# Six accumulator banks shared out anew between maxima and scores: four and two instead of three and three

## The chip, the cores and the metric

The kernel runs on one core of a Trainium2 chip. The metric is the device time of one execution in microseconds (us). TensorE multiplies matrices and writes only to the accumulator memory, which has eight banks of 128 partitions by 512 f32. VectorE reduces and copies, ScalarE applies functions, GpSimd does small elementwise steps, and SyncE issues most DMAs. The engines run side by side, each in the order of its own instructions, and wait for one another on semaphores.

## The reference

The input `x` has 2048 tokens of 256 numbers, the context 1601 rows of 192. Four steps follow, each added to x: cross attention with 16 heads of 16, a mixture of experts with one shared expert weight, cross attention again with other weights, and eight experts of 512 chosen tokens each. The change touches only the two attentions:

```python
q = (x @ q_w + q_b)          # 16 heads of 16
k, v = ...                   # from the 1601 context rows
attn = softmax(einsum('bhnd,bhmd->bhnm', q * hd ** -0.5, k), axis=-1)
out = einsum('bhnm,bhmd->bhnd', attn, v)
return out @ proj_w + proj_b
```

The softmax runs over all 1601 context rows, so each of 2048 x 16 rows of scores needs its maximum before its exponentials.

## The kernel before

Each layer's attention is cut into 16 units: four blocks of 512 tokens (`QB`), and in each four groups of four heads (`G`). A unit goes over 13 tiles of context rows (`kt`, 12 of 128 and one of 65). For one tile and one of its four heads j, TensorE multiplies the scores of 128 context rows by 512 tokens (`score`, L692), ScalarE takes their exponentials (`probabilities`, L1075), and TensorE weighs the values with them (`weigh`, L708, eight instructions for the four heads, called W below).

The maxima of a group are found one unit ahead. TensorE multiplies the same scores once more, turned, in 64 items of 128 tokens by 401 context rows (`max_item`, L667; 4 heads x 4 blocks of 128 tokens x 4 chunks), VectorE reduces each to a column (L1274) and joins the chunks of a round (L1279), GpSimd splits the result in three bf16 parts (L515 to L519), TensorE turns them (`turn_max`, L678), and ScalarE writes them as three more rows of the queries (`max_rows`, L1062), so that the next unit's scores come with the maximum subtracted.

The order on each engine is written out by hand and has no scheduler. Within tile kt TensorE does score 0, items, score 1, items, W of tile kt-1, items, score 2, items, score 3, items; the table `ITEMS` says how many items stand at each of the five places (for most tiles one at each, (1, 1, 1, 1, 1); for tiles 6 and 7 none at the last, with two at the first place of tiles 7 and 8). So between two W there are as a rule five items M and four scores S: M S2 M S3 M S0 M S1 M, where S2 and S3 belong to the tile begun before the first W. Behind tile 1 the attention's result is turned (`turn_attn`), behind tiles 10 and 11 and after tile 0's W maxima are turned. In three units of each layer queries of the next block are projected behind tiles 4 and 6 (`prep`), in three others the output is turned and projected behind tiles 4, 5, 6 and 8 (`post`). The last unit of each layer has no items: S0 S1 S2 W S3. Twelve of the 16 units lie in a loop of three turns of four. The first unit's 64 items stand before all of this, alone.

Each ring of banks has a count that makes TensorE wait until the reader of the bank's last contents is done: items on `s_mx` from VectorE, scores on `s_exp` from ScalarE. Of eight banks, 0 to 2 are for items, 3 to 5 for scores, 6 for W and 7 for the rest. In `bank_of` the second number is how far back the bank's last user is:

```python
return ((0, 1, 2, 1)[n] if n < 4 else (n - 4) % 3), {3: 2, 4: 4, 5: 2, 6: 4}.get(n, 3)
```

Of the kernel before, what the change touches and what calls it, by code (L numbers as in the profile page):

```python
# [5 lines left out]
ALU = mybir.AluOpType  # L6
ACT = mybir.ActivationFunctionType
AX = mybir.AxisListType
# [5 lines left out]
P = 128  # L14
# [37 lines left out]
def build_two_layers(nc, x, ctx_768, L0_xattn_q_w, L0_xattn_q_b, L0_xattn_kv_w, L0_xattn_kv_b,  # L52
# [8 lines left out]
    NC = C // P  # L61
# [4 lines left out]
    QB = N // 512  # L66
    G = H // 4
    KB = [(n, min(512, M - n)) for n in range(0, M, 512)]
    MC = -(-M // 4)
    MSTART = [min(n * (MC - 1), M - MC) for n in range(4)]  # L70
    assert MSTART[3] + MC == M and all(b - a <= MC for a, b in zip(MSTART, MSTART[1:]))
    SCALE = HD ** -0.5
# [19 lines left out]
    ROUND_OF = [0, 0, 1, 2]  # L92
    NR = len(ROUNDS)

    def bank_of(n):


        return ((0, 1, 2, 1)[n] if n < 4 else (n - 4) % 3), {3: 2, 4: 4, 5: 2, 6: 4}.get(n, 3)


    VTILES = [(0, 6), (4, 9)]
# [10 lines left out]
    with ExitStack() as ctx:  # L112
        def sb(name, shape, dt=F32):
            return ctx.enter_context(nc.sbuf_tensor(name, shape, dt))
# [4 lines left out]
        ps = ctx.enter_context(nc.psum_tensor("ps", [P, 8, 512], F32))  # L119
        MISC = 7  # L120
        PVB = 6
        SCB = 3


        xs = sb("x_resident", [P, NT, C])
# [24 lines left out]
        otok = sb("attn_tokens", [P, 4, C])  # L150
        oT = sb("attn_normed_T", [P, NC, 512])
        rden = sb("denominators", [P, 4, 4])
        mpart = sb("max_of_chunks", [P, NR, 8, 4])
        mwork = sb("max_work", [P, NR, 3, 8])
        mparts = sb("max_parts", [P, NR, 8, 3], BF16)
        st = sb("ln_stats", [P, NT, 6])
# [435 lines left out]
        def _(pe):  # L592
# [64 lines left out]
            def max_item(qb, g, n):  # L657

                j, t, chunk = n // 16, n // 4 % 4, n % 4
                h = 4 * g + j  # L660
                bank, ago = bank_of(n)
                mx_free.next()
                if mx_free.turn is not None or mx_free.n > ago:
                    pe.wait_ge(s_mx, mx_free.now() - ago)
                q0 = (qb & 1) * (H * 512) + h * 512 + t * P
                m0 = MSTART[chunk]
                ins = pe.matmul(ps[:, bank, 0:MC], Qs[0:MAXROW, bass.ds(q0, P)], ks[0:MAXROW, h, m0:m0 + MC],  # L667
                                start=True, stop=True)
                ins.then_inc(s_mxmm, 1)
# [15 lines left out]
            def score(qb, g, kt, j):  # L685
                r = rows(kt)
                h = 4 * g + j
                bank, ago = bank_of(4 * kt + j)
                sc_free.next()
                if sc_free.turn is not None or sc_free.n > ago:  # L690
                    pe.wait_ge(s_exp, sc_free.now() - ago)
                pe.matmul(ps[0:r, SCB + bank, :], ks[0:ROWS, h, kt * P:kt * P + r],  # L692
                          Qs[0:ROWS, bass.ds((qb & 1) * (H * 512) + h * 512, 512)],
                          start=True, stop=True).then_inc(s_sc, 1)
# [105 lines left out]
            def attention(layer):  # L800
                if layer == 0:
                    key_block(0, 6)
                    key_block(0, 7)
                pe.wait_ge(s_kt, NC * len(KB) * (layer + 1))
                for kt in range(*VTILES[layer]):
                    value_tile(layer, kt)
                pe.wait_ge(s_qt, qt_seen.now())
                turn_tokens(1)
                pe.wait_ge(s_v, KT * layer + VTILES[layer][1])
                turn_tokens(2)  # L810
                turn_tokens(3)
                pe.wait_ge(s_xT, 16 * layer + 8)
                pe.wait_ge(s_kstack[0], 96 * (layer + 1))
                pe.wait_ge(s_qstack, stack_seen.next(96))

                for n in range(64):
                    max_item(0, 0, n)
                    if n % 4 == 0 and n // 4 + VTILES[layer][1] < KT:
                        value_tile(layer, n // 4 + VTILES[layer][1])
                    if n == 44:  # L820
                        turn_max(0)
                    if n == 60:
                        turn_max(1)
                pe.wait_ge(s_v, KT * (layer + 1))
                pe.wait_ge(s_const, 3)
                pe.wait_ge(s_krows, 16 * (layer + 1))
                pe.wait_ge(s_kstack[1], 96 * (layer + 1))
                unit(0, 0, 0, nxt=(0, 1), first=True)
                with pe.Fori(0, QB - 1) as it:
                    turns = Turns(it, QB - 1, [  # L830
                        (norm_seen, 4), (qt_seen, NC), (xa_seen, 2), (mrow_seen, 16), (oTc_seen, 2), (mx_free, 256),
                        (mp_seen, 4 * NR), (sc_free, 52 * 4), (exp_seen, 52 * 4), (osb_seen, 4), (osbT_seen, 4), (stack_seen, 96)])
                    unit(1, it, 1, nxt=(it, 2), prep=it + 1)
                    unit(2, it, 2, nxt=(it, 3))
                    unit(3, it, 3, nxt=(it + 1, 0))
                    unit(4, it + 1, 0, nxt=(it + 1, 1), post=True)
                    turns.close()
                unit(1, QB - 1, 1, nxt=(QB - 1, 2))
                unit(2, QB - 1, 2, nxt=(QB - 1, 3))
                unit(3, QB - 1, 3)  # L840
                weigh(G - 1, KT - 1, (KT * 4 - 1) % 2)

                if layer == 0:
                    key_block(1, 0)
                turn_attn()
                if layer == 0:
                    key_block(1, 1)
                turn_back(0)
                turn_back(1)
                project_out(0)  # L850
                project_out(1)
                if layer == 0:
                    for n in range(2, 7):
                        key_block(1, n)
                    take_misc()
                    key_block(1, 7)
# [138 lines left out]
        def _(act):  # L995
# [72 lines left out]
            def probabilities(kt, j, par):  # L1068
                r = rows(kt)
                act.wait_ge(s_sc, sc_seen.next())  # L1070
                if j == 0:
                    pv_free.next()
                    if pv_free.waits():
                        act.wait_ge(s_pv, pv_free.now())
                act.activation(probs[0:r, par, j, :], ps[0:r, SCB + bank_of(4 * kt + j)[0], :], ACT.Exp, scale=SCALE).then_inc(s_exp, 1)  # L1075

            o2 = Count()

# [116 lines left out]
        def _(dve):  # L1195
# [70 lines left out]
            def max_item(n):  # L1266
                r = ROUND_OF[n // 16]
                first, k = 16 * ROUNDS[r][0], 4 * ROUNDS[r][1]
                if n == first:
                    mp_free.next()  # L1270
                    if mp_free.waits():
                        dve.wait_ge(s_mp, mp_free.now())
                dve.wait_ge(s_mxmm, mxmm.next())
                dve.tensor_reduce(mpart[:, r, (n - first) // 4, n % 4:n % 4 + 1], ps[:, bank_of(n)[0], 0:MC],  # L1274
                                  AX.X, ALU.max).then_inc(s_mx, 1)
                own_mx.next()
                if n == first + 4 * k - 1:
                    dve.wait_ge(s_mx, own_mx.now())
                    dve.tensor_reduce(mwork[:, r, 0, 0:k], mpart[:, r, 0:k, :], AX.X, ALU.max).then_inc(s_mm, 1)  # L1279
# [44 lines left out]
            def attention(layer):  # L1324
                stats(4, NT)
                variance(4, NT)
                inverse(4, NT)
                normed(4, NT)
                for n in range(64):
                    max_item(n)  # L1330
                unit(layer, 0, 0, nxt=True, first=True)
                dve.wait_ge(s_xb, layer + 1)
                with dve.Fori(0, QB - 1) as it:
                    turns = Turns(it, QB - 1, [(mine, 4), (qh, NC), (qp_free, NC), (mxmm, 256), (own_mx, 256), (mp_free, 4 * NR),
                                               (pv_seen, 52), (oTmm, 4), (pj, 2)])
                    unit(layer, it, 1, nxt=True, prep=True)
                    unit(layer, it, 2, nxt=True)
                    unit(layer, it, 3, nxt=True)
                    unit(layer, it, 0, nxt=True, post=it)
                    turns.close()  # L1340
                unit(layer, QB - 1, 1, nxt=True)
                unit(layer, QB - 1, 2, nxt=True)
                dve.wait_ge(s_xa, 2 * (QB - 1) + 2 * QB * layer)
                unit(layer, QB - 1, 3, early=True)
                copy_attn()
                if layer == 0:
                    dve.wait_ge(s_qparts, NC * QB)
                    rest_k(1, 0)
                divide(G - 1)
                if layer == 0:  # L1350
                    rest_k(1, 1)
                add_attn(QB - 1, 0)
                add_attn(QB - 1, 1)
                dve.wait_ge(s_xa, 2 * QB * (layer + 1))
                stats(3 * NT // 4, NT)
                variance()
# [216 lines left out]
```

## Time and profile before

| | us |
|---|---|
| median of 3 runs | 1920.6 |
| lowest and highest | 1920.12, 1921.44 |
| span of the profiled execution | 1921.9 |
| TensorE matmuls busy | 1738.1 (90%) |
| VectorE busy | 1295.1 (67%) |
| ScalarE busy | 1098.1 (57%) |
| GpSimd busy | 246.9 (13%) |

The profiled execution has its own time, the span of 1921.9 us from its first to its last recorded instruction; the three unprofiled runs lie 0.5 to 1.8 us under it. Busy time is the union of the instructions' durations on an engine. A matmul's recorded duration is longer than the time until the next one can start, because matmuls overlap; the rows of single instructions therefore have to be read by their starts.

### The profile page before, as it was taken

The page shows a single profiled execution, that of the slowest core. Times are in us where ns is not written, and L with a number is a line of the kernel's source. Part 1 is how long each engine was busy: PE and PEld are TensorE (multiplying, and loading weights), DVE is VectorE, ACT ScalarE, POOL GpSimd, SP SyncE. Part 2 cuts the span into 40 slices and gives each one's busy share as a digit, 9 for nine tenths or more (in the row PEclk, how much of TensorE's full clock was granted, in tenths as well). Part 3 has the DMA queues.
Part 4 walks back from the last instruction along what each step waited for, and adds up shares of the span by engine and source line. Part 5 has one row for each costly group of instructions (what it writes and reads, how often), then busy time and mean ns, then how long its engine had stood idle before and what let it go on. Part 6 is the DMA issues. An engine that isn't in the chain of part 4 may idle for free.

```text
span 1921.9 us, 32629 instructions
## 1 busy us (share of the span) xinstructions
PE 1738.1 (90%) x9388; PEld 728.3 (38%) x9388; DVE 1295.1 (67%) x2879; ACT 1098.1 (57%) x2058; POOL 246.9 (13%) x641
## 2 busy tenths in 40 slices
PE   6599999999999999846999999999999995399997
PEld 4323333333333332423333333333333323266765
DVE  5388886888688885435888868887888844612211
ACT  4147775777677777412477767776777782022221
POOL 3031000100010000100310001001000000124332
PEclk8579998999999999966799989999999997599999
DMA  8900300300030000373012003000300005025341
GB/s 181 138 1 17 34 2 3 50 2 1 3 50 1 1 1 1 61 108 49 1 27 24 2 3 51 2 1 19 34 2 2 1 1 197 22 66 128 75 126 22
DMA packets 52880, 72.58 MB, mean 38 GB/s; under 512 B 4106, under 2 KB 44689, under 8 KB 52562
## 3 DMA queue, kind: packets, MB, share of 16 engines
q1 hardware_dynamic: 46552, 61.90, 17.0%
q0 software_dynamic: 6144, 8.39, 2.5%
q8 instruction: 95, 1.56, 0.3%
q14 instruction: 89, 0.73, 0.1%
HBM read 50.62 MB, written 19.66 MB: 37 GB/s over the span
## 4 chain that ended last, share of the span: by engine, by line
PE 85%; DMA 6%; DVE 3%; ACT 3%; issue 2%; POOL 1%; SPq 1%; ACTq 0%; POOLq 0%; DVEq 0%
PE ps L708 22%; PE ps L667 22%; PE ps L692 20%; PE ps L970 6%; PE ps L989 6%; PE ps L678 2%; PE ps L733 2%; PE ps L650 2%; DMA query_stack<-q_parts_scratch 1%; DMA w_out<-in_L_xattn_Wo_dram 1%; DMA k_parts_scratch<-key_stack 1%; DMA q_parts_scratch<-parts 1%; ACT probs_or_tokens L1075 1%; PE ps L619 1%; PE ps L718 1%
## 5 line engine op out<-in xcount | busy, mean ns | idle before, releaser
L1274 DVE TENSOR_REDUCE max_of_chunks<-ps 128x1 f32<-128x401 f32 x2048 | 1047.3, 568 | 261.9 <-PE ps L667 251.2
L1075 ACT ACTIVATE probs_or_tokens<-ps 128x512 f32<-128x512 f32 (+1 forms) x1664 | 881.2, 598 | 327.3 <-PE ps L692 315.9
L667 PE MATMUL ps<-key_stack,query_stack 96*128 96x401 bf16 x2048 | 679.5, 353 | 31.4 <-DMA query_stack<-q_parts_scratch 30.0
L692 PE MATMUL ps<-query_stack,key_stack 99*128 (+2 forms) x1664 | 616.7, 386 | 24.2 <-issue 11.0
L708 PE MATMUL ps<-probs_or_tokens,values_and_ones 128*32 128x512 f32 (+1 forms) x3328 | 452.9, 612 | 2.7 <-ACT probs_or_tokens L1075 1.4
L667 PEld LDWEIGHTS ps<-key_stack,query_stack 96*128 (+1 forms) x2048 | 199.6, 99 | 552.2 <-DVE max_of_chunks L1274 308.4
L692 PEld LDWEIGHTS ps<-query_stack,key_stack 99*128 99x128 bf16 (+1 forms) x1664 | 164.4, 100 | 207.3 <-ACT probs_or_tokens L1075 50.8
L515 POOL TENSOR_TENSOR max_parts<-zero_column,max_work 128x4 bf16<-128x4 f32 (+1 forms) x96 | 19.9, 208 | 1041.7 <-DVE max_work L1279 1041.7
L970 PE MATMUL ps<-query_stack,key_stack 128*128 128x512 f32 x256 | 115.8, 607 | 0.7 <-ACT query_stack L1185 0.7
L989 PE MATMUL ps<-key_stack 128*128 128x256 f32 x512 | 113.5, 380 | 0.0
L708 PEld LDWEIGHTS ps<-probs_or_tokens,values_and_ones 128*32 128x32 f32 (+1 forms) x3328 | 66.1, 108 | 122.2 <-issue 67.3
L1190 ACT ACTIVATE key_stack<-ps,bias_columns 128x512 f32<-128x512 f32 x64 | 44.0, 687 | 119.0 <-PE ps L970 119.0
L1062 ACT ACTIVATE query_stack<-ps 3x512 bf16 (+1 forms) x128 | 72.1, 586 | 69.3 <-PE ps L678 67.8
L989 PEld LDWEIGHTS ps<-key_stack 128*128 128x128 f32 x512 | 96.2, 190 | 13.4 <-issue 1.0
L1539 DVE TENSOR_TENSOR query_stack<-ps,query_stack 128x256 f32<-128x256 f32 x32 | 13.6, 425 | 118.4 <-PE ps L989 118.4
L970 PEld LDWEIGHTS ps<-query_stack,key_stack 128*128 128x128 f32 x256 | 49.2, 194 | 57.9 <-issue 56.5
L578 POOL DMA_INDIRECT out_dram<-query_stack,slot_tokens x32 | 50.3, 1572 | 153.0 <-DVE query_stack L1543 153.0
L1185 ACT ACTIVATE query_stack<-ps 128x512 f32<-128x512 f32 x16 | 8.8, 595 | 103.3 <-PE ps L957 103.3
L1512 DVE TENSOR_SCALAR values_and_ones<-iota_row,values_and_ones 128x128 bf16<-128x128 bf16 x128 | 22.4, 258 | 49.9 <-PE ps L942 49.9
L1286 DVE COPY attn_T<-ps 128x512 f32<-128x512 f32 x32 | 21.8, 682 | 49.4 <-PE ps L708 49.4
L650 PE MATMUL ps<-x_normed_T,w_query 128*128 (+1 forms) x64 | 33.9, 662 | 22.0 <-DMA w_out<-in_L_xattn_Wo_dram 21.2
L500 POOL TENSOR_TENSOR parts<-rest_of_high_part,parts 128x512 bf16<-128x512 f32 x16 | 18.4, 1154 | 253.0 <-ACT parts L1054 253.0
(164 smaller groups left out, 907.5 us busy)
## 6 DMA issues: line engine op xcount, KB each, us to landing
key_stack<-in_L_ffn_W_dram SPq DMA_DIRECT2D x16, 1024.0 KB, 9.6
query_stack<-q_parts_scratch SPq DMA_DIRECT2D x48, 256.0 KB, 9.4
key_stack<-k_parts_scratch SPq DMA_DIRECT2D x24, 400.2 KB, 13.6
q_parts_scratch<-parts SPq DMA_DIRECT2D x24, 256.0 KB, 2.4
k_parts_scratch<-key_stack SPq DMA_DIRECT2D x4, 1200.8 KB, 10.4
x_resident<-in_x_dram SPq DMA_DIRECT2D x1, 2048.0 KB, 10.6
normed_tokens_scratch<-probs_or_tokens SPq DMA_DIRECT2D x4, 512.0 KB, 9.3
out_dram<-x_resident SPq DMA_DIRECT2D x1, 2048.0 KB, 11.8
```

Source lines behind the costliest of these rows:

```text
L578: pool.indirect_dma_start(out=out_rows, out_offset=bass.IndirectOffsetOnAxis(ap=ids[:, e, a:a + 1], axis=0), in_=og[s][:, a, :], in_offset ...
L650: ins = pe.matmul(ps[:, bank, :], wq[:, kc, c * P:(c + 1) * P], xT[:, kc, bass.ds(qb * 512, 512)], start=(kc == 0), stop=(kc == NC - 1))
L667: ins = pe.matmul(ps[:, bank, 0:MC], Qs[0:MAXROW, bass.ds(q0, P)], ks[0:MAXROW, h, m0:m0 + MC], start=True, stop=True)
L678: ins = pe.transpose(rowsT[:, n * P:(n + 1) * P], mparts[:, r, n, :], identb[:, :])
L692: pe.matmul(ps[0:r, SCB + bank, :], ks[0:ROWS, h, kt * P:kt * P + r], Qs[0:ROWS, bass.ds((qb & 1) * (H * 512) + h * 512, 512)], start=True ...
L708: ins = pe.matmul(ps[32 * j:32 * j + 32, PVB, :], vs[0:r, kt, 4 * g + j, :], probs[0:r, par, j, :], start=(kt == 0), stop=(kt == KT - 1), ...
L970: ins = pe.matmul(ps[:, 4 + n % 4, :], w1[s][:, kc, f * P:(f + 1) * P], xgT[:, kc, :], start=(kc == 0), stop=(kc == NC - 1))
L989: ins = pe.matmul(ps[:, a, 0:C], hid[:, f, a * P:(a + 1) * P], w2[s][:, f, :], start=(f == 0), stop=(f == NF - 1))
L1062: act.activation(Qs[MAXROW:ROWS, bass.ds(h0, 512)], ps[MAXROW:ROWS, MISC, :].bitcast(BF16)[:, j * 512:(j + 1) * 512], ACT.Copy).then_inc(s ...
L1075: act.activation(probs[0:r, par, j, :], ps[0:r, SCB + bank_of(4 * kt + j)[0], :], ACT.Exp, scale=SCALE).then_inc(s_exp, 1)
L1190: act.activation(hid[:, f, :], ps[:, 4 + (e * NF + f) % 4, :], ACT.Gelu, bias=b1c[:, e, f:f + 1]).then_inc(s_hid, 1)
L1274: dve.tensor_reduce(mpart[:, r, (n - first) // 4, n % 4:n % 4 + 1], ps[:, bank_of(n)[0], 0:MC], AX.X, ALU.max).then_inc(s_mx, 1)
```

## The change

Banks 0 to 3 now hold items, as two slots of two, and banks 4 and 5 hold scores in a ring of two. TensorE waits before the first item of a pair until the slot's pair before last has been reduced; the second item does not wait. VectorE reduces both banks of a pair with one instruction over 2 x 401 numbers, for half as many partial maxima. A score waits for the exponential of the score two before it, where it was three before it as a rule. Nothing else moves: the order of matmuls on TensorE, the exponentials on ScalarE and all DMAs are as before.

```diff
-    def bank_of(n):
-        return ((0, 1, 2, 1)[n] if n < 4 else (n - 4) % 3), {3: 2, 4: 4, 5: 2, 6: 4}.get(n, 3)
+    def max_bank(n):
+        return n % 4
+    def score_bank(n):
+        return n % 2
...
-        SCB = 3
+        SCB = 4
...
-        mpart = sb("max_of_chunks", [P, NR, 8, 4])
+        mpart = sb("max_of_chunks", [P, NR, 8, 2])
...
-                bank, ago = bank_of(n)
-                mx_free.next()
-                if mx_free.turn is not None or mx_free.n > ago:
-                    pe.wait_ge(s_mx, mx_free.now() - ago)
+                bank = max_bank(n)
+                if n % 2 == 0:
+                    mx_free.next()
+                    if mx_free.turn is not None or mx_free.n > 2:
+                        pe.wait_ge(s_mx, mx_free.now() - 2)
...
-                bank, ago = bank_of(4 * kt + j)
+                bank = score_bank(4 * kt + j)
                 sc_free.next()
-                if sc_free.turn is not None or sc_free.n > ago:
-                    pe.wait_ge(s_exp, sc_free.now() - ago)
+                if sc_free.turn is not None or sc_free.n > 2:
+                    pe.wait_ge(s_exp, sc_free.now() - 2)
...
-                dve.wait_ge(s_mxmm, mxmm.next())
-                dve.tensor_reduce(mpart[:, r, (n - first) // 4, n % 4:n % 4 + 1], ps[:, bank_of(n)[0], 0:MC],
-                                  AX.X, ALU.max).then_inc(s_mx, 1)
+                if n % 2 == 0:
+                    return
+                dve.wait_ge(s_mxmm, mxmm.next(2))
+                bank = max_bank(n - 1)
+                dve.tensor_reduce(mpart[:, r, (n - first) // 4, n % 4 // 2:n % 4 // 2 + 1], ps[:, bank:bank + 2, 0:MC],
+                                  AX.XY, ALU.max).then_inc(s_mx, 1)
```

The first place is TensorE in the first unit of layer 0, from one W to the next, in tiles 4 and 5; L667 is an item, L692 a score, L708 a W. Before:

```order
L708 MATMUL ps<-probs_or_tokens,values_and_ones 32x512 x3
L667 MATMUL ps<-key_stack,query_stack 128x401 [waits max_reduced]
L692 MATMUL ps<-query_stack,key_stack 128x512 [waits probs_ready]
L667 MATMUL ps<-key_stack,query_stack 128x401 [waits max_reduced]
L692 MATMUL ps<-query_stack,key_stack 128x512 [waits probs_ready]
L667 MATMUL ps<-key_stack,query_stack 128x401 [waits max_reduced]
L692 MATMUL ps<-query_stack,key_stack 128x512 [waits probs_ready]
L667 MATMUL ps<-key_stack,query_stack 128x401 [waits max_reduced]
L692 MATMUL ps<-query_stack,key_stack 128x512 [waits probs_ready]
L667 MATMUL ps<-key_stack,query_stack 128x401 [waits max_reduced]
L708 MATMUL ps<-probs_or_tokens,values_and_ones 32x512 [waits probs_ready]
```

And of the changed kernel, where the lines are L670, L695 and L711:

```order
L711 MATMUL ps<-probs_or_tokens,values_and_ones 32x512 x3
L670 MATMUL ps<-key_stack,query_stack 128x401
L695 MATMUL ps<-query_stack,key_stack 128x512 [waits probs_ready]
L670 MATMUL ps<-key_stack,query_stack 128x401 [waits max_reduced]
L695 MATMUL ps<-query_stack,key_stack 128x512 [waits probs_ready]
L670 MATMUL ps<-key_stack,query_stack 128x401
L695 MATMUL ps<-query_stack,key_stack 128x512 [waits probs_ready]
L670 MATMUL ps<-key_stack,query_stack 128x401 [waits max_reduced]
L695 MATMUL ps<-query_stack,key_stack 128x512 [waits probs_ready]
L670 MATMUL ps<-key_stack,query_stack 128x401
L711 MATMUL ps<-probs_or_tokens,values_and_ones 32x512 [waits probs_ready]
```

No matmul moved. Every second item lost its wait, and all four scores kept theirs, but each now names the exponential of one score later. The second place is VectorE in tile 2 of the first unit in the loop, before it divides the attention by its sums. Before:

```order
L1273 REGISTER_ALU
L1274 TENSOR_REDUCE max_of_chunks<-ps 128x1 [waits max_scores_multiplied]
L1289 ISA
L1291 RECIPROCAL denominators<-ps 128x16 [waits attn_transposed]
L1201 REGISTER_ALU
L1292 TENSOR_TENSOR attn_tokens<-ps,denominators 128x4x64 [waits vector_steps]
L1273 REGISTER_ALU
```

And of the changed kernel:

```order
L1278 REGISTER_ALU
L1280 TENSOR_REDUCE max_of_chunks<-ps 128x1 [waits max_scores_multiplied]
L1295 ISA
L1297 RECIPROCAL denominators<-ps 128x16 [waits attn_transposed]
L1204 REGISTER_ALU
L1298 TENSOR_TENSOR attn_tokens<-ps,denominators 128x4x64 [waits vector_steps]
L1278 REGISTER_ALU
```

The steps around the division stand as they did; the reduction ahead of it is now that of two items.

## Rows read from the trace of the kernel before

**Rows 1.** The page: span, busy time, and TensorE's granted clock in 40 slices

```profile
span 1921.9 us, 32629 instructions
PE 1738.1 (90%) x9388; PEld 728.3 (38%) x9388; DVE 1295.1 (67%) x2879; ACT 1098.1 (57%) x2058; POOL 246.9 (13%) x641
...
PEclk8579998999999999966799989999999997599999
```

**Rows 2.** The chain that ended last, starts of W: start, us, what

```profile
422.02 1.00 PE ps L708 x8
...
424.99 0.99 PE ps L708 x8
427.82 1.00 PE ps L708 x8
```

**Rows 3.** Timeline of one tile: start, us, engine, line, operation, operands, idle time before

```profile
425.91 0.34 PE L667 MATMUL ps<-key_stack,query_stack 96*128 96x401 bf16 x1
426.10 0.38 PE L692 MATMUL ps<-query_stack,key_stack 99*128 x1
...
426.51 2.07 ACT L1075 ACTIVATE probs_or_tokens<-ps 128x512 f32<-128x512 f32 x4 [0.90 <-PE ps L692]
...
427.10 0.33 PE L667 MATMUL ps<-key_stack,query_stack 96*128 96x401 bf16 x1
...
427.27 0.38 PE L692 MATMUL ps<-query_stack,key_stack 99*128 x1
...
427.49 0.33 PE L667 MATMUL ps<-key_stack,query_stack 96*128 96x401 bf16 x1
...
427.75 1.07 PE L708 MATMUL ps<-probs_or_tokens,values_and_ones 128*32 128x512 f32 x8
...
428.75 0.34 PE L667 MATMUL ps<-key_stack,query_stack 96*128 96x401 bf16 x1
```

**Rows 4.** Groups of instructions: count, busy us, mean ns, idle before, releaser

```profile
L1274 DVE TENSOR_REDUCE max_of_chunks<-ps 128x1 f32<-128x401 f32 x2048 | 1047.3, 568 | 261.9 <-PE ps L667 251.2
L1075 ACT ACTIVATE probs_or_tokens<-ps 128x512 f32<-128x512 f32 (+1 forms) x1664 | 881.2, 598 | 327.3 <-PE ps L692 315.9
...
L1448 DVE TENSOR_SCALAR_CACHE_REDUCE values_and_ones<-values_and_ones,threshold_bits 128x2048 bf16<-128x2048 f32 x8 | 18.8, 2346 | 9.3 <-ACT values_and_ones L1181 9.0
```

**Rows 5.** Waits in the whole span: engine, line, released by, us, times, longest

```profile
PEld ps L667 <- DVE max_of_chunks L1274: 308.4, 503, 1.1
```

**Rows 6.** Timeline, tile 0 to 1: a score that waits for an exponential

```profile
414.25 2.34 ACT L1075 ACTIVATE probs_or_tokens<-ps 128x512 f32<-128x512 f32 x4
...
414.45 0.38 PE L692 MATMUL ps<-query_stack,key_stack 99*128 x1 [0.28 <-ACT query_stack L1062]
...
415.51 0.10 PEld L692 LDWEIGHTS ps<-query_stack,key_stack 99*128 99x128 bf16 x1 [0.40 <-ACT probs_or_tokens L1075]
```

**Rows 7.** Timeline, tile 12 to 0 of the next unit

```profile
411.02 1.56 ACT L1075 ACTIVATE probs_or_tokens<-ps 65x512 f32<-65x512 f32 x3 [0.28 <-PE ps L692]
...
411.74 0.38 PE L692 MATMUL ps<-query_stack,key_stack 99*128 x1
```

**Rows 8.** Timeline, one tile of layer 0's last unit, without items

```profile
757.61 1.07 PE L708 MATMUL ps<-probs_or_tokens,values_and_ones 128*32 128x512 f32 x8
...
758.61 0.82 PE L692 MATMUL ps<-query_stack,key_stack 99*128 99x512 bf16 x3
759.03 2.06 ACT L1075 ACTIVATE probs_or_tokens<-ps 128x512 f32<-128x512 f32 x4 [0.33 <-PE ps L692]
...
759.69 0.39 PE L692 MATMUL ps<-query_stack,key_stack 99*128 99x512 bf16 x1 [0.26 <-ACT probs_or_tokens L1075]
...
760.01 1.07 PE L708 MATMUL ps<-probs_or_tokens,values_and_ones 128*32 128x512 f32 x8
```

**Rows 9.** Stretches: length, busy us of PE, PEld, DVE, ACT, POOL, granted clock

```profile
745.00:748.30 3.30, 2.35 (x17) 0.61 (x17) 0.69 (x1) 2.79 (x7) 0.73 (x4) 1.00 0.01 2
748.30:752.00 3.70, 3.70 (x15) 1.04 (x16) 0.00 (x0) 1.80 (x4) 0.00 (x0) 0.54 0.02 4
```

More of the change, by code:

```diff
@@ L830, in attention @@
                     turns = Turns(it, QB - 1, [
-                        (norm_seen, 4), (qt_seen, NC), (xa_seen, 2), (mrow_seen, 16), (oTc_seen, 2), (mx_free, 256),
+                        (norm_seen, 4), (qt_seen, NC), (xa_seen, 2), (mrow_seen, 16), (oTc_seen, 2), (mx_free, 128),
                         (mp_seen, 4 * NR), (sc_free, 52 * 4), (exp_seen, 52 * 4), (osb_seen, 4), (osbT_seen, 4), (stack_seen, 96)])
@@ L1074, in probabilities @@
                         act.wait_ge(s_pv, pv_free.now())
-                act.activation(probs[0:r, par, j, :], ps[0:r, SCB + bank_of(4 * kt + j)[0], :], ACT.Exp, scale=SCALE).then_inc(s_exp, 1)
+                act.activation(probs[0:r, par, j, :], ps[0:r, SCB + score_bank(4 * kt + j), :], ACT.Exp, scale=SCALE).then_inc(s_exp, 1)
             o2 = Count()
@@ L1333, in attention @@
                 with dve.Fori(0, QB - 1) as it:
-                    turns = Turns(it, QB - 1, [(mine, 4), (qh, NC), (qp_free, NC), (mxmm, 256), (own_mx, 256), (mp_free, 4 * NR),
+                    turns = Turns(it, QB - 1, [(mine, 4), (qh, NC), (qp_free, NC), (mxmm, 256), (own_mx, 128), (mp_free, 4 * NR),
                                                (pv_seen, 52), (oTmm, 4), (pj, 2)])
```

## The prediction

> **What bounds the kernel now.** I read the page first: TensorE is busy for 90% of the span, VectorE for 67%, and the granted clock is nearly full over most slices [rows 1]. That alone does not say whether TensorE waits. The chain that ended last does: in the attention it is an unbroken row of TensorE's pieces, and W starts every 2.83 us (424.99 to 427.82) [rows 2]. The timeline of one such tile shows why [rows 3]. I call its start W = 0. The starts of TensorE follow one another by what it needs itself: W takes 1.00 until the first item (427.75 to 428.75), an item 0.19 until the score after W (425.91 to 426.10) and 0.17 elsewhere (427.10 to 427.27), a score 0.22 until the next item (427.27 to 427.49), the last item 0.26 until W (427.49 to 427.75). Added up: 1.00 + 0.19 + 4 x 0.22 + 3 x 0.17 + 0.26 = 2.84. Nothing is left for a wait: TensorE is the bound, and every wait that is added on it is paid in full.
>
> VectorE's waits look like the opposite: the weight loads of items are put down to VectorE for 308.4 us in 503 waits [rows 5]. But these loads run beside the W in front of them; their idle time is mostly the length of W. VectorE itself stands idle 261.9 us in front of its reductions [rows 4]. It is rarely the one waited for; where it divides, one tile takes 2.97 instead of 2.84 (422.02 to 424.99) [rows 2].
>
> **The scores' ring of two.** What has to be known is how long a score's bank stays taken. From rows 3: score 2 starts at 426.10, its exponential at 426.51, 0.41 later. Four exponentials in a row take 2.07 with 0.598 each [rows 3, 4], so they follow at (2.07 - 0.598) / 3 = 0.49. Score to exponential's end: 0.41 + 0.60 = 1.01. What follows the end: in the last unit score 2 waits for the exponential of the score three before it, S3; that starts at 759.03, ends at 759.63, and the score goes at 759.69 [rows 8], 0.06 more. The one ordinary place where a score already waits like this agrees: S3 at 414.45, its exponential 0.41 later until 415.46, the score at 415.51 [rows 6]. So a score may follow 1.07 after the score two before it, and the one behind it 1.07 + 0.49 = 1.56 after the same score, since exponentials queue.
>
> Now the tile again, from W = 0: item 1.00; S2 1.19; item 1.41; S3 1.58; item 1.80; S0 could go at 1.97, but its bank is S2's: 1.19 + 1.07 = 2.26. Item 2.48. S1 could go at 2.65, but its bank is S3's: 1.19 + 1.56 = 2.75. Item 2.97, W 3.23. S2 and S3 of the next round come after W and find their banks long free (the exponentials of S0 and S1 end at 3.27 and 3.76, and S2 comes at 4.42). The tile goes from 2.84 to 3.23: **0.39 us a tile**, of which 0.29 is S0's wait and 0.10 S1's. Queued behind each are all later matmuls, W too. Where two items stand between S0 and S1 and none before S0 (from tile 6 to 7 and 7 to 8), S1 comes 1.07 + 0.22 + 0.34 = 1.63 after S2 and the tile grows by 0.46.
>
> Which tiles pay this? Those in which nothing else stands between S3 and S0. Behind tile 1 and behind tiles 10 and 11 TensorE turns things, which covers the wait but for 0.03; from tile 0 to 1 the score waited already [rows 6]. From 12 to 0, S0 may go when the exponential that starts at 411.02 is done, at 411.68; two items and S1 follow at 412.24, where S1 now starts at 411.74 [rows 7]: 0.50. The tile with the division pays 0.26, from 2.97 to 3.23. A unit: 5 x 0.39 + 0.26 + 2 x 0.46 + 0.50 + 0.06 = 3.69.
>
> Of a layer's 16 units, eight are such: 29.5. The first has no division: 3.8. Three with queries projected behind tiles 4 and 6 save 0.39 and 0.46 there: 3 x 2.84 = 8.5. Three with the output behind tiles 4, 5, 6 and 8 save 1.63: 3 x 2.06 = 6.2, less 0.50 for each of two turns of the loop, where TensorE stops between tile 12 and tile 0 anyway: 5.2. The last unit has no items. Now W starts every 2.40; S3 at 1.00, its exponential from 1.42 to 2.02, S2 at 2.08 [rows 8]. With two banks S0 goes at 1.22, S1 only when S3's exponential is done, 2.08, and S2 when S0's is done: that starts behind S3's at 1.91, ends at 2.51, so S2 goes at 2.57 and W 0.32 later at 2.89. Eleven tiles at 0.49 and some 0.3 at its start: 5.7. The layer: 29.5 + 3.8 + 8.5 + 5.2 + 5.7 = 52.7, two layers **105.4 us**.
>
> **The maxima's pairs.** No reduction of 802 numbers is in the trace. From 401 numbers in 0.568 to 2048 in 2.346 by another of VectorE's passes that ends in one column [rows 4] is 1.08 ns a number, which gives 1.00 for a pair; below it can't be less than the 0.57 of one, above I take two apart, 1.14, and use 1.00. five items a tile are 2.5 pairs, 2.5 us of 3.23. The tightest place is the item between S0 and S1 (2.48 after W) when the pair in its slot was ended by the item at 1.00: ready 0.37 later as an item takes 0.34 to its end [rows 3], reduced at 2.37, freed at 2.43. It fits, and even 0.10 more would be hidden, since S1 behind it waits until 2.75 for its own reason. With the pair at 1.14 it would be at the edge. The division, which now costs 0.13 on the path, meets a VectorE with 0.7 us to spare a tile. In the first unit's 64 items alone VectorE takes 1047.3 / 2048 = 0.51 an item now and 0.50 in pairs [rows 4], under 1 us a layer; two slots, in which no second item overtakes, may cost as much. I take nothing. Fewer waits of items save TensorE nothing where they had been met. The last pair of a group is joined 0.4 later, under the W that now comes 0.5 later: nothing.
>
> By the Trainium skill (VectorE: DVE Perf Modes, Rules for kernel authors) operations on VectorE should be made fewer rather than their semaphores. By the rows it does shorten VectorE's work a little: 2 x 0.51 busy against 1.00, 0.02 us a pair, 20 us over 1024 pairs. Were that the path, the kernel would end 20 under the time before; VectorE is not what is waited for, so the sum takes none of it. By that rule the end comes nearer to the first rival's.
>
> Sum against the profiled execution: 1921.9 + 105.4 = 2027.3; the median lies 1.3 under the span, so **2026**.
>
> **The rivals.** *Faster, VectorE frees the path.* Were the 308.4 us of rows 5 real waits, pairs would remove many. What can be seen of them: 0.13 in the tile with the division, in 28 units, and up to 1 us of each layer's first items: 1920.6 - 4 - 2 = 1915. It decides only if a score is not held, that is if S0 and S1 went at 1.97 and 2.36 although the exponentials of S2 and S3 end at 2.20 and 2.69; against it stands the score at 415.51 [rows 6]. 3 in 100.
>
> *Only S0's wait counts.* If the exponential let its bank go 0.06 earlier than rows 8 say and S1's share were hidden, 0.30 x 230 tiles and 0.4 x 22 in the last units: 78, so 1999. The ring holds, less of it shows. 12 in 100.
>
> *The clock falls.* In 745.0 to 748.3 TensorE was busy for 2.35 of 3.30 us at full clock, and in the 3.7 us behind it the clock was 0.54, the lower level of 1.2 GHz for nearly all of it [rows 9]. The changed tile leaves TensorE idle for at most 0.39 of 3.23, far less than that; the last unit's tile 0.5 of 2.89. One such fall in each of 32 units costs about 1.9 us, half of 3.7: 60 on top, 2086. By the Trainium skill (TensorE: Matmul & The Clock Gate, A second HAM failure mode) short idle gaps of TensorE between groups of matmuls, from cycling through banks, made the clock swing in another kernel; this speaks against the change. Here the last unit's tiles with a gap in each ran with W as fast as elsewhere (1.07 both) [rows 3, 8]. 6 in 100.
>
> *A pair costs far more.* Above 3.23 / 2.5 = 1.29 us VectorE becomes the bound; at 1.45 a tile would take 3.63 instead of 3.23, with 30 units of 13 tiles 156 on top: 2180. No row speaks for it. 2 in 100. *Nothing changes* needs the gains of the first rival to fit the losses: 1 in 100. The rest, 76 in 100, is the forecast.
>
> **How the numbers follow.** The forecast's own range: 8 x 9 + 9 + 3 x 7 + 13 + 11 = 126 tiles of a layer pay, 252 in all; 0.07 off in each is 18 us, and the terms of the last unit and the first are unsure by 5. That is 2003 to 2049. To hold 8 in 10 it reaches towards the case with S0's wait alone and a few falls of the clock: **1990 to 2056**. The measurement tells about 0.2%, 4 us, from no change: faster 0.03, same 0.01, slower 0.96.
>
> **What the profile of the changed kernel would show.** W starts 3.23 apart in ordinary tiles, 3.30 from tile 6 to 8, and still some 3.27 behind the tiles with turning; 2.89 in the last unit. Scores (L695) get about 100 us of waits put down to exponentials where they had few. VectorE's reductions: 1024 of about 1.00 us, busy in all near 980. TensorE's gap in front of S0 is 0.29, in front of S1 0.10. TensorE's clock stays full between the same places. I would be wrong if W stayed at 2.84, if items rather than scores were held, or if W took 1.9 us in many tiles.

## The result, and the profile after

The changed kernel takes 2039.85 us (median of four runs, 2038.23 to 2040.46), the kernel before 1920.36 beside it (1919.81 to 1921.44). The ratio is 1.062, with a 95% interval of 1.0605 to 1.0635: 119.5 us slower. The profiled executions differ by 2036.3 - 1921.9 = 114.4 us. The profiled run of the changed kernel took 2038.23 in all, 1.9 more than its span, and it was the fastest of the four; the profiled execution of before, with a span above all its unprofiled times, was among its slowest: by the same 1.9 it took about 1923.8. The 5 us between 114.4 and 119.5 are that scatter.

The page of the changed kernel, beside [rows 1] and [rows 4]: span, busy times, granted clock, and the two groups that empty the banks.

```profile
span 2036.3 us, 30141 instructions
PE 1792.2 (88%) x9388; PEld 707.4 (35%) x9388; DVE 1244.3 (61%) x1855; ACT 1127.1 (55%) x2058; POOL 246.8 (12%) x641
...
PEclk8579998999899999976799999998999998589999
...
L1280 DVE TENSOR_REDUCE max_of_chunks<-ps 128x1 f32<-128x802 f32 x1024 | 996.9, 990 | 415.9 <-PE ps L670 404.8
L1078 ACT ACTIVATE probs_or_tokens<-ps 128x512 f32<-128x512 f32 (+1 forms) x1664 | 910.0, 594 | 404.7 <-PE ps L695 379.4
```

VectorE has half as many reductions, 0.990 us each, and 50 us less to do in all. It is idle 415.9 us in front of them instead of 261.9. Nothing came of what it saved. TensorE's clock is what it was, a mean of 0.924 in both.

The chain that ended last, starts of W in the middle of the first layer, beside [rows 2]:

```profile
447.37 0.99 PE ps L711 x8
...
450.61 0.99 PE ps L711 x8
...
453.84 0.99 PE ps L711 x8
...
457.07 0.99 PE ps L711 x8
```

W takes 0.99 as before and starts every 3.23 us instead of 2.84. The timeline of the third of these tiles, beside [rows 3] (the timeline gives W's own start; the chain's piece begins 0.07 later, at the recorded end of the item before it):

```profile
453.77 1.07 PE L711 MATMUL ps<-probs_or_tokens,values_and_ones 128*32 128x512 f32 x8
...
454.94 0.38 PE L695 MATMUL ps<-query_stack,key_stack 99*128 x1
...
455.34 0.38 PE L695 MATMUL ps<-query_stack,key_stack 99*128 x1
...
455.36 2.24 ACT L1078 ACTIVATE probs_or_tokens<-ps 128x512 f32<-128x512 f32 x4 [0.99 <-PE ps L695]
455.54 2.07 DVE L1280 TENSOR_REDUCE max_of_chunks<-ps 128x1 f32<-128x802 f32 x2 [0.67 <-PE ps L670]
455.56 0.33 PE L670 MATMUL ps<-key_stack,query_stack 96*128 96x401 bf16 x1
456.01 0.10 PEld L695 LDWEIGHTS ps<-query_stack,key_stack 99*128 99x128 bf16 x1 [0.57 <-ACT probs_or_tokens L1078]
...
456.50 0.10 PEld L695 LDWEIGHTS ps<-query_stack,key_stack 99*128 99x128 bf16 x1 [0.38 <-ACT probs_or_tokens L1078]
...
457.00 1.06 PE L711 MATMUL ps<-probs_or_tokens,values_and_ones 128*32 128x512 f32 x8
```

From W = 453.77: S2 at 1.17, S3 at 1.57, S0 at 2.24, S1 at 2.73, W at 3.23. Both waits name the exponential. S0 comes 1.07 after S2, the time that a bank stays taken by [rows 3] and [rows 8]. Between the item at 455.56 and S0 stand 0.45 us, where an item needs 0.17.

What each interval between two W costs can be read off the two chains side by side, since both show all 416 W. In the first layer, from first to last W, 658.9 became 712.2; in the second 652.5 became 711.4.

### The profile page after: what moved, and what is told of

Its sections match the earlier page's. It is cut to its first block, busy times and chain, and to the rows that moved or that the text cites. A ratio compares the mean times of both kernels' runs of the same rounds, so it can differ in the third digit from the quotient of the medians.

```text
span 2036.3 us, 30141 instructions
## 1 busy us (share of the span) xinstructions
PE 1792.2 (88%) x9388; PEld 707.4 (35%) x9388; DVE 1244.3 (61%) x1855; ACT 1127.1 (55%) x2058; POOL 246.8 (12%) x641
## 4 chain that ended last, share of the span: by engine, by line
PE 75%; ACT 9%; DMA 5%; DVE 4%; issue 4%; POOL 1%; SPq 1%; ACTq 0%; POOLq 0%; DVEq 0%
PE ps L711 21%; PE ps L695 19%; PE ps L670 16%; ACT probs_or_tokens L1078 8%; PE ps L973 6%; PE ps L992 5%; PE ps L681 2%; DVE max_of_chunks L1280 2%; PE ps L652 2%; PE ps L736 2%; DMA query_stack<-q_parts_scratch 1%; DMA w_out<-in_L_xattn_Wo_dram 1%; DMA k_parts_scratch<-key_stack 1%; DMA q_parts_scratch<-parts 1%; PE ps L621 1%
## 5 line engine op out<-in xcount | busy, mean ns | idle before, releaser
L1280 DVE TENSOR_REDUCE max_of_chunks<-ps 128x1 f32<-128x802 f32 x1024 | 996.9, 990 | 415.9 <-PE ps L670 404.8
L1078 ACT ACTIVATE probs_or_tokens<-ps 128x512 f32<-128x512 f32 (+1 forms) x1664 | 910.0, 594 | 404.7 <-PE ps L695 379.4
L670 PE MATMUL ps<-key_stack,query_stack 96*128 96x401 bf16 x2048 | 677.5, 354 | 38.5 <-DMA query_stack<-q_parts_scratch 28.2
L695 PE MATMUL ps<-query_stack,key_stack 99*128 (+2 forms) x1664 | 639.2, 390 | 81.4 <-ACT probs_or_tokens L1078 40.3
L711 PE MATMUL ps<-probs_or_tokens,values_and_ones 128*32 128x512 f32 (+1 forms) x3328 | 453.5, 616 | 1.4 <-ACT probs_or_tokens L1078 1.4
L670 PEld LDWEIGHTS ps<-key_stack,query_stack 96*128 (+1 forms) x2048 | 195.3, 100 | 492.4 <-issue 281.5
L695 PEld LDWEIGHTS ps<-query_stack,key_stack 99*128 99x128 bf16 (+1 forms) x1664 | 163.8, 99 | 388.9 <-ACT probs_or_tokens L1078 258.7
L973 PE MATMUL ps<-query_stack,key_stack 128*128 128x512 f32 x256 | 114.4, 602 | 0.7 <-ACT query_stack L1188 0.7
L711 PEld LDWEIGHTS ps<-probs_or_tokens,values_and_ones 128*32 128x32 f32 (+1 forms) x3328 | 66.2, 109 | 138.5 <-issue 121.6
```

The source lines that it names most:

```text
L711: ins = pe.matmul(ps[32 * j:32 * j + 32, PVB, :], vs[0:r, kt, 4 * g + j, :], probs[0:r, par, j, :], start=(kt == 0), stop=(kt == KT - 1), ...
L973: ins = pe.matmul(ps[:, 4 + n % 4, :], w1[s][:, kc, f * P:(f + 1) * P], xgT[:, kc, :], start=(kc == 0), stop=(kc == NC - 1))
L1078: act.activation(probs[0:r, par, j, :], ps[0:r, SCB + score_bank(4 * kt + j), :], ACT.Exp, scale=SCALE).then_inc(s_exp, 1)
L1280: dve.tensor_reduce(mpart[:, r, (n - first) // 4, n % 4 // 2:n % 4 // 2 + 1], ps[:, bank:bank + 2, 0:MC], AX.XY, ALU.max).then_inc(s_mx, 1)
```

## The experiments

Kernels of one group ran on the same chip beside the kernel before. For the first group (experiments 1 to 4) it took 1921.76 us, for the second (5 to 8) 1919.78.

**1. The scores' ring alone.** Items stay in three banks and are reduced one by one.

```diff
-                bank, ago = bank_of(4 * kt + j)
+                bank, ago = (4 * kt + j) % 2, 2
```

> The kernel before with one part of the change alone: scores in a ring of two banks (a score waits for the exponential of the score two before it); items stay in three banks and are reduced one by one. Theory (the scores' ring is the cause): W starts 3.23 us apart in ordinary tiles and 2.89 in the last unit, as in the changed kernel, and the kernel takes 2030 us, within 4, since only the first unit's items escape the pairs. Rival (the pairs or their slots of two cause it): tiles stay at 2.84 and the time at 1921 to 1925.

Measured: 2035.42 us, ratio 1.060 (1.058 to 1.0623); span 2033.1. The chain of this kernel, starts of W:

```profile
407.48 0.99 PE ps L708 x8
...
410.71 0.99 PE ps L708 x8
...
414.01 1.00 PE ps L708 x8
```

3.23 in ordinary tiles, 3.30 from tile 6 to 7, and 2.89 in the last unit. From first to last W the layers take 712.6 and 711.1, as in the whole change. The loss is that of the scores' ring; the pairs are not needed for it. The total is 1.4 above the interval that I gave; its span is 111 us above that of before.

**2. Four banks for items, but no pairs.** The changed kernel with one reduction an item. On TensorE's side:

```diff
-                if n % 2 == 0:
-                    mx_free.next()
-                    if mx_free.turn is not None or mx_free.n > 2:
-                        pe.wait_ge(s_mx, mx_free.now() - 2)
+                mx_free.next()
+                if mx_free.turn is not None or mx_free.n > 4:
+                    pe.wait_ge(s_mx, mx_free.now() - 4)
```

> The changed kernel with its items in a ring of four single banks, each reduced by an instruction of its own as before; scores in two banks. Theory: tiles stay at 3.23; what is given back is only the first units' items, so 2030 us, within 4, equal to the kernel with three banks for items and two for scores. Rival (the pair's late release holds TensorE in the tiles): tiles fall to 3.1 or less and the time under 2000. Second rival (pairs save VectorE time that counts): slower than 2044.

Measured: 2021.84 us, ratio 1.053 (1.0503 to 1.0556). Tiles stay at 3.23, so both rivals fall. But 18 us under the changed kernel is more than I allowed: 2021.84 lies 4 below the lowest time of my range. Its layers take 713.9 and 710.4 from first to last W, no less; all of the gain lies ahead of each layer's first W. That comes at 114.1 instead of 123.6 in the first layer, and in the second 151.1 after the last W of the first instead of 155.7. There the 64 items stand alone, with value tiles between them. In the changed kernel's timeline of this place (L621 are value tiles, L670 items):

```profile
75.83 0.51 PE L670 MATMUL ps<-key_stack,query_stack 96*128 96x401 bf16 x1 [0.42 <-DVE max_of_chunks L1280]
...
76.14 1.91 PE L621 MATMUL ps<-query_stack,context_T 128*128 128x256 f32 x4
...
77.84 1.21 PE L670 MATMUL ps<-key_stack,query_stack 96*128 96x401 bf16 x3
...
78.42 1.89 DVE L1280 TENSOR_REDUCE max_of_chunks<-ps 128x1 f32<-128x802 f32 x2 [1.75 <-PE ps L670]
79.47 0.10 PEld L670 LDWEIGHTS ps<-key_stack,query_stack 96*128 96x128 bf16 x1 [1.14 <-DVE max_of_chunks L1280]
79.47 0.51 PE L670 MATMUL ps<-key_stack,query_stack 96*128 96x401 bf16 x1 [0.42 <-DVE max_of_chunks L1280]
```

The first item of a pair stands ahead of the value tile, the second behind it. So VectorE has nothing to reduce while the value tile runs (idle 1.75), and TensorE then waits for the pair: 3.64 us for four items and a value tile, where the kernel before takes 3.23 (value tiles at 85.30 and 88.53). The same place with four single banks:

```profile
75.77 1.54 PE L669 MATMUL ps<-key_stack,query_stack 96*128 96x401 bf16 x4
...
76.34 2.02 DVE L1276 TENSOR_REDUCE max_of_chunks<-ps 128x1 f32<-128x401 f32 x4 [1.02 <-PE ps L669]
...
77.11 1.91 PE L621 MATMUL ps<-query_stack,context_T 128*128 128x256 f32 x4
...
78.81 1.54 PE L669 MATMUL ps<-key_stack,query_stack 96*128 96x401 bf16 x4
...
80.15 1.91 PE L621 MATMUL ps<-query_stack,context_T 128*128 128x256 f32 x4
...
82.79 1.03 PE L621 MATMUL ps<-query_stack,context_T 128*128 128x256 f32 x4
```

3.04 us for the same work, and no item waits. The last two rows show a second difference: from 82.79 on a value tile takes 1.03 us instead of 1.91, because TensorE's granted clock has risen from its lower level (a mean of 0.88 from 80 to 90 us, where the changed kernel has 0.50). Six steps of 0.60 would be 3.6 us of the 9.5; the rest lies in what the clock gives and in stretches that I did not take apart.

**3. Items moved to where the scores wait.** The kernel of experiment 2, with the items of tiles 2 to 9 behind S3 and S0 and none around S2 and S3; the table says for tiles 3 to 5:

```diff
-(1, 1, 1, 1, 1)
+(2, 0, 0, 0, 3)
```

> As the kernel with four single item banks and two score banks, with the items of tiles 2 to 9 moved: none around S2 and S3, which come straight behind W, then three items, S0, two items, S1, W. Same number of items and scores. Theory: a score is held until 1.07 after the score two before it, so with S2 at 1.02 instead of 1.19 and all items behind S3 the wait is covered by items: S0 at 2.09, S1 at 2.65, W at 2.97 instead of 3.23. About 0.26 less in each of 8 tiles of most units: 50 us less than with the items spread, about 1980. Rival (the loss is TensorE's clock or VectorE): no gain, within 10 us of the kernel it is made from.

Measured: 1981.31 us, ratio 1.032 (1.0296 to 1.0337), 40.5 under experiment 2, where I expected 50 less and about 1980. The chain:

```profile
428.45 0.99 PE ps L710 x8
...
431.41 0.99 PE ps L710 x8
...
434.43 0.99 PE ps L710 x8
...
437.39 0.99 PE ps L710 x8
```

2.96 where it was 3.23. The second of these three takes 3.02, and from tile 7 to 8, where six items stand in place of five, 3.42 replaces 3.30; such tiles are why the sum is 40 and not 50. The number of matmuls and of banks is the same; what changed is the order, and with it the distance between scores that share a bank. The cause stated in the prediction holds: the time from a score to the release of its bank, not the amount of work.

**4. Six score banks where they are free.** The kernel before, with the item banks lent to the scores in each layer's last unit.

```diff
+                if wide:
+                    bank, ago = WIDE[(4 * kt + j) % 6], 6      # WIDE = [-3, -2, -1, 0, 1, 2], from bank 3
+                    if kt == j == 0:
+                        pe.wait_ge(s_mx, mx_free.now())
```

> The kernel before with more score banks where nothing else needs them: in each layer's last unit, which has no items, scores go through six banks, the three of the items too; everything else as before. Theory: there a score waits for the exponential three before it and W starts 2.40 apart; with six it is only held by W's own wait for the exponential of S3: 1.00 + 0.42 + 0.60 + 0.1 = 2.12. 22 tiles by 0.28 is 6 us: 1914, ratio 0.997. Rival (ScalarE is the bound in the last unit): 2.40 stays and the time is 1920.

Measured: 1912.26 us, ratio 0.9956 (0.994 to 0.9972), faster than before. The chain in the last unit of its first layer, beside [rows 8] where W started every 2.40:

```profile
755.47 1.06 PE ps L713 x8
...
757.54 1.07 PE ps L713 x8
...
759.62 1.07 PE ps L713 x8
```

2.07 or 2.08, where 2.12 was expected. With three banks it was 2.40, in the changed kernel with two it is 2.89:

```profile
816.41 1.00 PE ps L711 x8
...
819.30 0.99 PE ps L711 x8
```

The kernel gains 9.5 us, more than the 22 steps of 0.32 make (7). The steps into the last unit are shorter too: in the first layer 3.16 and 2.41 instead of 4.07 and 3.61, and in the second of these the clock stayed at 1.00 where it had been 0.64.

**5. Four item banks at the start.** The kernel before, with the bank that scores do not use yet lent to the 64 items that stand alone.

```diff
-                bank, ago = bank_of(n)
+                bank, ago = (n % 4, 4) if alone else bank_of(n)
```

> The kernel before with one thing changed: the 64 items of each layer's first unit, which stand alone, go through four single banks (0 to 3, the fourth is a score bank that is not yet in use) instead of three; from the first scores on all is as before. Theory: the deeper ring lets VectorE reduce while TensorE multiplies value tiles, as in the kernel with four single item banks, whose first W came 5.9 and 4.5 us earlier in the two layers: 10 us less, 1911, ratio 0.9945. Rival (that gain came from the placement of the scores or from another clock): within 2 us of before.

Measured: 1911.0 us, ratio 0.9962 (0.9946 to 0.9977). The first W comes at 112.3 instead of 120.0, and 151.5 instead of 155.6 after the first layer's last. Faster than before, by 9 us; so the start's gain in experiment 2 comes with the ring of four and not with the placement of the scores. It does not rule out the clock: here too value tiles take 1.03 us, from 76.69 on, while in the kernel before they take 1.91 to the last. How much of the 9 us is waiting saved and how much is clock stays open.

**6. Both together.**

> The kernel before with six score banks in each layer's last unit and four item banks for each layer's first 64 items. Theory: the two gains lie in different places and add: 9 + 10 = 19 us less, 1902, ratio 0.990. Rival (one of them is taken back by a later wait, for example the load of layer 1's weights): no better than 1911.

Measured: 1903.62 us, ratio 0.9919 (0.9903 to 0.9936), 16 us under the kernel before. It is the fastest of all kernels here. Its six runs spread from 1897.9 to 1907.7, so the sum of the two gains, 18, is met only within that.

**7. Pairs in the units, singles at the start.** The changed kernel with the start of experiment 2.

> The changed kernel, with the 64 items that stand alone at each layer's start reduced one by one in a ring of four banks; everywhere else pairs and slots of two as in the change, scores in two banks. Theory (pairs cost only where items stand alone): the 14 us by which the changed kernel's two starts are later than with single reductions go away, 2024, and tiles stay at 3.23. Rival (pairs cost in the tiles too): over 2034.

Measured: 2024.93 us, ratio 1.0551 (1.0534 to 1.0568), against 2021.84 for singles throughout and 2039.85 for pairs throughout. From first to last W the layers take 712.4 and 711.3, as with pairs throughout (712.2 and 711.4) and with singles throughout (713.9 and 710.4). Singles at the two starts give back 15 us; singles in the tiles too are 3 us less, which is within the spread of either kernel's runs. So what the pairs cost lies at the two starts, and nothing to be told from noise in the tiles.

**8. The other way round.** Two banks for items, four for scores.

> The other way round: items in a ring of two single banks, scores in a ring of four. Theory (a ring of two banks is too short for either, since the reader's latency does not fit between two uses): an item may go 0.34 + 0.57 + 0.07 = 0.98 us after the item two before it at the earliest, which puts W at 3.25 instead of 2.84 in ordinary tiles, and the time at 2035, within 20. Rival (it is ScalarE alone that needs banks, VectorE has time to spare): tiles stay at 2.84 to 2.9 and the time under 1950.

Measured: 2124.54 us, ratio 1.1068 (1.1052 to 1.1084). Slower as the theory says, and by far more than its 2035. An item follows the item two before it 1.00 us later (701.73 to 702.73), as worked out, and ordinary tiles take 3.30, or 3.30 and 3.38 by turns, instead of 3.25. What I left out, as I read it and without an experiment of its own, are the other tiles: items stand close together there too, and the turning of tiles does not lie between two items that share a bank, as it lies between S3 and S0. The tile behind which eight matmuls turn maxima takes 3.93 instead of 3.48, the two at the start of a unit 4.29 and 3.73 instead of 3.61 and 3.28. The largest step is that of the tile in which VectorE divides, 3.87 instead of 2.84 (227.00 to 230.87). One such wait in its timeline:

```profile
702.12 0.33 PE L667 MATMUL ps<-key_stack,query_stack 96*128 96x401 bf16 x1
702.73 0.10 PEld L667 LDWEIGHTS ps<-key_stack,query_stack 96*128 x1 [0.73 <-DVE max_of_chunks L1274]
702.73 0.34 PE L667 MATMUL ps<-key_stack,query_stack 96*128 96x401 bf16 x1 [0.28 <-DVE max_of_chunks L1274]
```

Two items that need 0.17 between them are 0.61 apart. In its last unit, with four score banks and no items, W starts every 2.08, as with six.

## Why the prediction was right, and which of its steps missed

*TensorE is the bound, so a wait is paid in full.* Right: 0.39 more in a tile is 0.39 more in the chain.

*The time that a bank stays taken.* Right. 0.41 + 0.60 + 0.06 = 1.07 was measured as 1.07 (454.94 to 456.01), the second score 0.49 behind. The tile's ledger gave 2.26, 2.75 and 3.23 for S0, S1 and W; the timeline has 2.24, 2.73 and 3.23. From tile 6 to 8 3.30 was forecast and found, in the last unit 2.89.

*Which tiles pay.* Right for the turning tiles (0.00 behind tile 10, 0.03 or 0.04 behind 1 and 11), for those with projections (0.00), and for the tile with the division, 2.97 to 3.23. In the three units of a layer that project queries, the tile from 8 to 9 pays 0.22 and not 0.39, since it took 3.01 before. The step from tile 12 to 0 was mis-sized: 0.50 forecast, 0.56 to 0.69 found, and 0.32 into the last unit. In the changed kernel's timeline of one of them S0 comes 1.14 after S2 (434.86 to 436.00) and the next item 0.32 after S0, not 0.22:

```profile
434.86 0.60 PE L695 MATMUL ps<-query_stack,key_stack 99*65 x2
...
436.00 0.38 PE L695 MATMUL ps<-query_stack,key_stack 99*128 x1 [0.54 <-ACT probs_or_tokens L1078]
...
436.31 0.11 PEld L670 LDWEIGHTS ps<-key_stack,query_stack 96*128 x2 [0.24 <-issue]
```

The idle time is put down to issue; what is behind it stays open. It is 2 to 3 us in all.

*The sum of a layer.* 52.7 was forecast. The first layer has 53.3, the second 58.9. That the first comes so near is in part luck: its twelve ordinary steps from tile 12 to 0 cost 7.4 instead of 6.0, and its first tile takes 1.0 less than before (3.60 instead of 4.60), where no change was forecast. The second's extra 6 lie in a few intervals. Where its loop turns back the first time three of them take 1.5 less than before, the second time 3.6 more; its first tile takes 1.2 more; and at the start of its last unit two take 2.7 more. In the chain that last place reads

```profile
1663.12 0.99 PE ps L711 x8
...
1667.38 1.87 PE ps L711 x8
...
1671.91 1.00 PE ps L711 x8
```

and in stretches (columns as in [rows 9])

```profile
1663.00:1667.30 4.30, 3.40 (x18) 0.86 (x17) 0.69 (x1) 3.56 (x7) 0.75 (x4) 0.97 0.00 0
1667.30:1671.90 4.60, 4.13 (x21) 1.45 (x24) 1.21 (x4) 2.25 (x5) 0.00 (x0) 0.66 0.00 0
811.00:830.00 19.00, 15.10 (x83) 2.94 (x75) 0.00 (x0) 13.95 (x27) 0.00 (x0) 1.00 0.01 1
```

TensorE was busy for 3.40 of 4.30 us at nearly full clock, and then went partly at its lower level of 1.2 GHz, with a mean of 0.66, as [rows 9] showed for the first layer of the kernel before. It is no fixed price of the change: in experiment 1 TensorE was busy for 3.10 of 3.99 us ahead of this place in both layers, and the clock fell in the first (a mean of 0.63) and stayed at 1.00 in the second. So the rival with the clock holds at single places, for a few us, and not in the tiles: these ran at 1.00 with W at 0.99, in the last unit too, where TensorE was busy for only 15.10 of 19.00 us. The 2086 of this rival is out. By the Trainium skill (TensorE: Matmul & The Clock Gate, A second HAM failure mode) short idle gaps between groups of matmuls made the clock swing in another kernel. The trace does not bear that out for the gaps of 0.28 and 0.09 us in each tile here.

*The pairs.* The price of one, 1.00, was measured as 0.990, and in the tiles they cost nothing, as said. VectorE's saving was put at 20 us in one place, and at 67 by the 980 of busy time in another; it was 50. The step that failed is "I take nothing" for the 64 items that stand alone. I weighed VectorE's time per item there, and not that the two items of a pair lie on both sides of a value tile. It costs the changed kernel 3.6 us against before in the first layer (first W at 123.6 instead of 120.0), and the six steps from value tile to value tile, 21.9 us instead of 19.7, make 2.2 of them. In the second layer the three steps take longer too (11.0 instead of 10.0), but the whole stretch does not (155.7 against 155.6); what gave the 1.0 us back is open. Against singles in the same four banks the pairs cost 15, the earlier rise of the clock included.

*The sum.* 3.6 at the start, 0.6 and 6.2 more in the two layers, and 1.4 less after the last W make the 9 us between 105.4 and 114.4. The other 5 between forecast and median are no step of the kernel's: I took the median as lying 1.3 under the span, and it lay 3.5 above it. The sign, the place and the size of the main term held; 2026 was forecast, 2039.85 measured, inside 1990 to 2056.

*The rivals.* That VectorE frees the path is out: 50 us less of its work gained nothing. That only S0's wait counts is out: S1's 0.10 is there. That a pair costs far more is out at 0.990. The waits put down to exponentials were forecast as about 100 us. The starts of W have them, but the list of waits has 40.3 us on TensorE's matmuls and 258.7 on its weight loads. In the tile above S0 starts 0.28 later than it could; its load is listed with 0.57 of idle time, which includes the matmul that runs meanwhile, and from the recorded end of the item before it (455.89) to S0 only 0.12 are left. Neither is the time lost; the starts show it.

## What to carry to other kernels

A ring of banks is deep enough when the time between two uses of one bank, in the order of the engine that fills it, is longer than fill, reader's latency and release together (here 1.07 us for a score, and 1.16 for the one behind it, whose exponential has to queue). Average load of the reader says little about it: ScalarE was 57% busy, and a third bank was still worth 114 us. Work out this distance tile by tile from the starts in the timeline, since a large step such as W bunches the other uses together; then either add a bank or move other work between them (40 us here). Banks that another ring does not use for a while, at a stage's start or end, can be lent: 16 us for two places. Reducing two banks at once cost time where the two were not filled close together (3.64 us instead of 3.23 around a value tile); I would expect a gain only where VectorE is what is waited for, and no run here shows one.

## What the runs showed that I had not expected

Fewer, longer VectorE instructions saved little: 2048 of 0.568 us were 1047.3 us of busy time and 1024 of 0.990 are 996.9, because single ones overlap (0.51 busy each). The clock of TensorE was at its lower level for all of the first 64 items in both kernels (0.50 from 70 to 120 us), and rose for a while between 74 and 83 us in all five with four single item banks at the start (experiments 2, 3, 5, 6 and 7) and in none of the others. So the start gains more than its waits. Why it rises there and not in the kernel before, where TensorE's matmuls are recorded as busy for 10.00 us of the ten from 80 to 90, stays open. And two rings that look alike differ: taking one bank from the scores costs 114 us, giving them one of the items' costs 205.
